# Adding a norm's beta in ScalarE's copy of the turned rows, in a four-engine transformer kernel

## The edit

In 39 norms, POOL's step `n1` now only scales, and leaves the result in Y. PE turns Y instead of X, and ACT adds beta in its copy: after the turn beta is one number for each partition, which `activation` takes as its bias. For the later addition POOL adds beta to the rows in a step of its own, `beta`, which comes later in its list. Where Y is written anew (`ff` on ACT, `z` on DVE), that write waits for POOL's `beta`. The betas as columns come from a new step at the start, `betas`: PE turns five of the rows, ACT copies a column of each. It is PE's first step. The lists of all engines are written anew, most of them with few places exchanged; PE's has 42 steps with fillings, 88 fillings in all, where it had 30 and 73.

```diff
+BETAS = ["n1_b", "n2_b", "e6_b", "e7_b", "e8_b"]
...
     "PE": """
-        0.0.0 x@0; 0.0.1 x@1+8; 0.0.0 pq@0 pk@1; 0.0.3 x@2+5; 0.0.1 pq@3; 0.0.2 x@0; 0.0.0 first@1; 0.0.3 pv@2; 0.0.0
+        0.1.0 betas@0; 0.0.0 x@1 pq@1; 0.0.1 x@2+2; 0.0.0 pk@3; 0.0.1 pq@2; 0.0.2 x@4; 0.0.3 x@5+4; 0.0.0 first@3+3;
...
     "DVE": """
-        0.0.0 qm; 0.0.1 qm; 0.0.2 qm; 0.0.3 qm; 0.0.0 qf nz; 0.0.1 qf; 0.0.0 lm lrow; 0.0.2 qf; 0.0.0 mx1 mx0; 0.1.0
-        split; 0.0.0 mx3; 0.0.3 qf; 0.0.2 nz; 0.0.1 nz; 0.0.0 mx2 nm; 0.0.3 nz; 0.0.2 lm; 0.0.1 lm; 0.0.0 mrow; 0.0.2
+        0.0.0 qm; 0.0.1 qm; 0.0.2 qm; 0.0.3 qm; 0.0.0 qf nz lm lrow; 0.0.2 qf; 0.0.1 qf; 0.0.0 mx0 mx1; 0.1.0 split;
+        0.0.3 qf; 0.0.0 mx2; 0.0.1 nz; 0.0.0 mx3; 0.0.2 nz; 0.0.0 nm; 0.0.3 nz; 0.0.1 lm; 0.0.2 lm; 0.0.0 mrow; 0.0.1
...
+        beta = sb("beta", [P, len(BETAS)])
...
                     elif name == "x1":
-                        once.wait_ge(*(vec if a == 8 and section.group == GROUPS - 1 else pool).at("x1", a, s))
-                        turn(X[s], use)
+                        if a == 8 and section.group == GROUPS - 1:
+                            once.wait_ge(*vec.at("x1", a, s))
+                            turn(X[s], use)
+                        else:
+                            once.wait_ge(*pool.at("scaled", "x1", a, s))
+                            turn(Y[s], use)
+                    elif name == "betas":
+                        once.wait_ge(*row_in.at())
+                        t = room(*use)
+                        for k, beta_row in enumerate(BETAS):
+                            mm = pe.transpose(t[:, 96 * k:96 * k + 128], rowb(beta_row), K32("ident"))
+                        mm.then_inc(*banks.full(*use))
...
+                    elif name == "betas":
+                        move(beta[:], full.rearrange("p (k c) -> p k c", c=96)[:, :, 0], use, *use)
+                    elif name == "x1" and not (a == 8 and section.group == GROUPS - 1):
+                        k = BETAS.index(f"n{a}_b" if a < 3 else f"e{a}_b")
+                        once.wait_ge(*operand.at("betas", 1, 0, ago=section.group))
+                        move(xf[s][:], full, use, *use, f=ACT.Identity, bias=beta[:, k:k + 1])
...
                     elif name == "ff":
+                        if not (a == 8 and section.group == GROUPS - 1):
+                            once.wait_ge(*pool.at("x1", a, s))
...
                     elif name == "z":
+                        once.wait_ge(*pool.at("x1", a, s))
...
-                def affine(name, *tag):
+                def scale(*tag):
 
                     s = tag[-1]
                     once.wait_ge(*vec.at("scaled", *tag))
                     once.wait_ge(*pool.at("rstd", *tag))
+                    g_.tensor_tensor(Y[s][:], Y[s][:], rstd[lane(tag)][:].unsqueeze(2).broadcast_to((P, NT, 128)),
+                                     ALU.mult).then_inc(*pool.mark("scaled", *tag))
+
+                def add_beta(name, *tag):
+
+                    s = tag[-1]
                     if section.group == 0:
                         once.wait_ge(*row_in.at())
-                    g_.tensor_tensor(X[s][:], Y[s][:], rstd[lane(tag)][:].unsqueeze(2).broadcast_to((P, NT, 128)),
-                                     ALU.mult).then_inc(*pool.mark("scaled", *tag))
                     once.wait_ge(*pool.at("scaled", *tag))
-                    g_.tensor_tensor(X[s][:], X[s][:], rowb(name + "_b").unsqueeze(1).broadcast_to((P, NT, 128)),
+                    g_.tensor_tensor(X[s][:], Y[s][:], rowb(name + "_b").unsqueeze(1).broadcast_to((P, NT, 128)),
                                      ALU.add).then_inc(*pool.mark(*tag))
...
                     elif name == "n1":
                         if not (a == 8 and section.group == GROUPS - 1):
-                            affine(f"n{a}" if a < 3 else f"e{a}", "x1", a, s)
+                            scale("x1", a, s)
+                    elif name == "beta":
+                        add_beta(f"n{a}" if a < 3 else f"e{a}", "x1", a, s)
```

More of the change, by code:

```diff
@@ L58 @@
[L58 to L67, removed]
@@ L173 @@
-        1.8.2 x1@0+8 ff@0; 1.8.3 x1@1+2 ff@0+4
+        0.1.0 betas@0; 0.0.0 x@1 pq@1; 0.0.1 x@2+2; 0.0.0 pk@3; 0.0.1 pq@2; 0.0.2 x@4; 0.0.3 x@5+4; 0.0.0 first@3+3;
+        0.0.3 pv@2; 0.0.0 length@3; 0.0.2 pq@0; 0.0.0 maskrow@1; 0.0.3 pq@3; 0.0.0 A0@23 pv@2; 0.0.3 pk@0; 0.0.2 pk@1;
+        0.0.1 pk@4; 0.0.2 first@5+4; 0.0.1 pv@0; 0.0.2 pv@1; 0.0.0 A1@13; 0.0.1 first@1+5 length@4+6; 0.0.3 first@0;
+        0.0.2 length@1; 0.0.0 maxrow@5+1; 0.0.1 maskrow@0+1; 0.0.2 maskrow@1; 0.0.3 length@4; 0.0.0 B0@13+2; 0.0.2
@@ new lines @@
+        A0@02; 0.0.1 A0@31; 0.0.3 maskrow@4; 0.0.1 A1@03; 0.0.0 v0@5 v1 B1@13; 0.0.1 maxrow@5; 0.0.0 t0@0; 0.0.3
+        A0@21; 0.0.0 v2@0 v3; 0.0.2 A1@31; 0.0.1 B0@02; 0.0.0 t1@6; 0.0.2 maxrow@7+1; 0.0.1 B1@12 v0@6 v1; 0.0.3
+        A1@01; 0.0.1 v2@7 v3 t0@6; 0.0.2 B0@02; 0.1.0 x1@7; 0.0.3 maxrow@2; 0.0.1 t1@3; 0.0.2 v0@0; 0.1.0 kv@1 pq@6
+        pv@1 pk@3; 0.0.2 v1; 0.0.3 B0@23; 0.0.2 t0@0; 0.1.0 first@1; 0.0.3 B1@13; 0.1.1 x1@0; 0.1.0 length@1; 0.0.3
+        v0@4 v1 v2@1; 0.1.1 kv@0; 0.1.0 maskrow@5; 0.1.1 pq@2 pk@0; 0.1.0 A0@23; 0.1.1 pv@2; 0.0.3 t0@0; 0.3.0 ctx@3;
@@ new lines @@
+        0.0.3 v3; 0.1.0 A1@23; 0.0.2 B1@10; 0.5.0 ksum@6; 0.0.3 t1@7; 0.2.1 kv@4; 0.2.0 kv@5; 0.1.0 maxrow@6; 0.0.2
+        v2@2 v3; 0.1.0 B0@03; 0.0.2 t1@4; 0.5.0 pv@5; 0.1.0 B1@01; 0.1.3 x1@4; 0.1.0 v0@5 v1; 0.1.1 first@2; 0.1.0
+        v2@3 v3; 0.5.1 ksum@0; 0.1.2 x1@1; 0.1.0 t0@4; 0.2.0 pv@3; 0.1.3 kv@1; 0.1.1 length@2; 0.1.2 pq@5; 0.1.3 pq@0
+        pv@1; 0.1.2 kv@2; 0.1.3 pk@3; 0.1.1 maskrow@0; 0.5.2 ksum@4+2; 0.2.0 pk@5; 0.1.1 A0@03; 0.1.2 pv@2; 0.1.3
+        first@3; 0.1.1 A1@02; 0.1.2 pk@2; 0.1.3 length@3; 0.1.0 t1@6; 0.2.2 kv@7; 0.1.3 maskrow@3; 0.3.1 ctx@0; 0.5.3
@@ new lines @@
+        ksum@1; 0.1.2 first@2; 0.1.1 maxrow@0; 0.5.1 pv@1; 0.1.2 length@0; 0.5.0 maskrow@7; 0.1.1 B0@12 B1@02; 0.1.2
+        maskrow@2; 0.1.1 v0@3 v1; 0.1.2 A0@23; 0.2.1 pk@2; 0.1.1 t0@3 v2@0 v3; 0.1.2 A1@23; 0.2.1 pv@1; 0.5.1
+        maskrow@0; 0.1.1 t1@2; 0.2.3 kv@3; 0.2.0 x1@6; 0.3.3 ctx@7; 0.3.2 ctx@1; 0.1.2 maxrow@3; 0.2.0 fc1@6; 0.1.2
+        B0@12; 0.2.0 fc2@1; 0.1.2 B1@32 v0@0 v1; 0.1.3 A0@12; 0.5.2 pv@6; 0.1.2 t0@7; 0.1.3 A1@01; 0.1.2 v2@6 v3;
+        0.2.2 pk@7; 0.1.2 t1@6; 0.5.3 pv@4; 0.5.2 maskrow@5; 0.2.1 x1@7; 0.2.2 pv@0; 0.2.1 fc1@1+1; 0.2.0 q@4+1; 0.2.1
@@ new lines @@
+        fc2@0+2; 0.1.3 maxrow@1; 0.2.0 pq@2; 0.1.3 B0@23+2; 0.2.2 x1@1+3; 0.2.0 A0@12 A1@32; 0.1.3 v0@0 v1 t0@0; 0.2.2
+        fc1@1; 0.1.3 B1@23; 0.2.2 fc2@0; 0.2.0 maxrow@1; 0.1.3 v2@2; 0.2.3 pk@3; 0.2.0 B0@23; 0.1.3 v3; 0.2.3 pv@1;
+        0.1.3 t1@0; 0.2.0 B1@13; 0.2.1 q@1; 0.2.0 v0@0 v1 v2@2; 0.5.3 maskrow@3; 0.2.0 v3 t0@0; 0.2.1 pq@1; 0.2.0
+        t1@2; 0.3.0 o@0+3; 0.2.1 A0@12; 0.2.2 q@1; 0.3.0 wo@0; 0.2.1 A1@23; 0.2.2 pq@1; 0.2.3 x1@2 fc1@2; 0.2.1
+        maxrow@1; 0.2.2 A0@23; 0.3.0 x@0; 0.2.3 fc2@2; 0.3.0 up0@3; 0.2.1 B0@03; 0.3.0 up1@4 up2@3; 0.2.2 A1@30; 0.2.1
@@ new lines @@
+        x@1+1; 0.7.0 v0@2 v1@3; 0.7.1 ff@0; 0.6.3 pv@1 pq@0 pk@2; 0.7.2 x1@1; 0.6.3 ksum@3; 0.7.1 x@4+2; 0.6.3
+        maskrow@3; 0.7.2 ff@1; 0.7.1 ksum@0; 0.6.3 A0@1; 0.7.1 pk@4 pq@1; 0.7.2 x@5; 0.6.3 maxrow@0; 0.7.1 maskrow@2
+        pv@3; 0.7.2 ksum@4; 0.6.3 B0@0; 0.7.1 A0@1; 0.7.2 maskrow@4; 0.8.0 x1@5; 0.7.2 pk@6; 0.6.3 v0@7 v1@5; 0.7.1
+        maxrow@4; 0.7.2 pq@6 pv@7 A0@0; 0.7.1 B0@1; 0.8.0 ff@4; 1.0.0 x@5; 0.7.2 maxrow@0; 0.7.1 v0@1 v1@4; 1.0.0
+        pv@0; 0.7.3 x1@1; 1.0.0 pq@2; 0.7.2 B0@2; 0.7.3 ff@3; 1.0.0 pk@2; 0.7.2 v0@3 v1@0; 0.7.3 x@1+1; 1.0.0 first@2;
@@ new lines @@
+        0.7.3 pv@1 ksum@0; 1.0.0 length@2; 0.8.1 x1@3; 0.7.3 pq@4 pk@5 maskrow@3; 0.8.1 ff@0; 1.0.1 x@1; 1.0.0
+        maskrow@2; 0.7.3 A0@2+1; 1.0.1 pv@3; 1.0.0 A0@03; 1.0.1 pq@2; 0.7.3 maxrow@3; 0.8.2 x1@4; 1.0.1 pk@5; 1.0.0
+        A1@03; 0.7.3 B0@1; 1.0.1 first@0; 0.8.2 ff@1; 1.0.2 x@0; 1.0.0 maxrow@2; 1.0.1 length@3; 0.7.3 v0@4 v1@1;
+        1.0.0 B0@13; 1.0.2 pq@0; 1.0.1 maskrow@1; 1.0.0 B1@21; 1.0.1 A0@30; 1.0.0 v0@4 v1; 1.0.2 pk@5; 1.0.1 A1@13;
+        0.8.3 x1@4; 1.0.0 t0@0 v2@1 v3; 1.0.2 first@4; 1.0.1 maxrow@1; 1.0.0 t1@5; 1.0.2 pv@2 length@3; 0.8.3 ff@4;
@@ new lines @@
+        1.0.3 x@3; 1.0.2 maskrow@5; 1.0.1 B0@03; 1.0.2 A0@21; 1.0.3 pq@6 pk@7 pv@0; 1.0.1 B1@12; 1.0.3 first@1; 1.0.1
+        v0@0; 1.0.3 length@1; 1.0.2 A1@23; 1.0.3 maskrow@1; 1.1.0 kv@2; 1.0.1 v2@3 v3; 1.1.0 x1@2 pk@1; 1.0.3 A0@13;
+        1.0.2 maxrow@4+1; 1.0.1 v1; 1.1.0 pq@1; 1.0.1 t0@0 t1@2; 1.0.2 B0@23 B1@01; 1.0.3 A1@32; 1.0.2 v0@0; 1.1.0
+        first@1; 1.0.2 v1 v2@2 v3; 1.0.3 maxrow@3; 1.1.0 length@0; 1.1.1 x1@1; 1.0.2 t0@4 t1@2; 1.1.1 pq@1 kv@3; 1.0.3
+        B0@23; 1.1.1 pv@1; 1.1.0 maskrow@0; 1.0.3 B1@13 v0@4 v1 v2@5+1; 1.1.0 A0@01; 1.0.3 v3; 1.1.0 pv@4 A1@03; 1.2.0
@@ new lines @@
+        kv@5; 1.0.3 t1@2; 1.1.2 x1@3; 1.1.1 pk@4; 1.0.3 t0@5; 1.1.2 pq@3; 1.3.0 ctx@6; 1.1.0 maxrow@4; 1.1.1 first@7;
```

(89 more changed lines are left out.)

386 lines of the change are left out of this document (136 added, 250 removed).

## The program it belongs to

```python
# block 0, norms n1 and n2
x1 = _layernorm(x + z, ln1_g, ln1_b)            # (x - m) / sqrt(v + EPS) * g + b
z = _mha(x1, context, Wq2, Wk2, Wv2, mask1, causal=False)
x2 = _layernorm(x1 + z, ln2_g, ln2_b)
z = jnp.maximum(x2 @ fc1_w.T + fc1_b, 0.0) * mask0
z = (z @ fc2_w.T + fc2_b) * mask0
return _layernorm(x2 + z, ln3_g, ln3_b)
# block 3, norms e6, e7 and e8
for i in range(L):
    enc = _mha_layer(q, k, v, Wq[i], bq[i], Wk[i], bk[i], Wv[i], bv[i], gamma[i], beta[i])  # ends in a norm
    enc = jax.nn.leaky_relu(enc @ Wff[i] + bff[i], negative_slope=0.2) + enc
    q, k, v = (enc, enc, enc)
```

## Baseline

| | |
|---|---|
| time before, median of 3 | 972.04 us (971.81 to 972.45) |
| profiled execution | 969.08 us, its span 967.1 us |
| PE, PEld busy | 891.9 us (92%), 650.9 us (67%) |
| DVE busy | 791.3 us (82%) |
| ACT busy | 603.8 us (62%) |
| POOL busy | 321.0 us (33%) |
| chain that ended last | PE 43%, DVE 43%, ACT 6%, POOL 3% |

### One profiled run, no edit

The page is one execution under the profiler, slowest core; times in us unless marked ns, Lnnn a source line. Parts: engine busy times, 40 slices in busy tenths (PEclk is TensorE's granted clock), DMA queues, the critical chain, the costliest instruction groups (busy, mean ns, idle before and its releaser), DMA issues.

```text
span 967.1 us, 41172 instructions
## 1 busy us (share of the span) xinstructions
PE 891.9 (92%) x18598; PEld 650.9 (67%) x18598; DVE 791.3 (82%) x2202; ACT 603.8 (62%) x890; POOL 321.0 (33%) x389
## 2 busy tenths in 40 slices
...
DMA packets 13729, 13.63 MB, mean 14 GB/s; under 512 B 618, under 2 KB 13171, under 8 KB 13299
## 3 DMA queue, kind: packets, MB, share of 16 engines
...
## 4 chain that ended last, share of the span: by engine, by line
PE 43%; DVE 43%; ACT 6%; POOL 3%; issue 2%; DMA 1%; SPq 1%; POOLq 0%; DVEq 0%; ACTq 0%
DVE mx L1421 11%; PE pair L731 9%; PE pair L804 5%; PE pair L969 4%; DVE stats L1144 4%; PE pair L718 4%; PE pair L988 3%; DVE Y L1167 3%; PE pair L964 3%; PE pair L837 3%; DVE Y L1154 2%; DVE X L1299 2%; ACT PT L1065 2%; PE pair L946 2%; PE pair L1002 2%
## 5 line engine op out<-in xcount | busy, mean ns | idle before, releaser
L1065 ACT ACTIVATE PT<-pair 128x1024 f32<-128x1024 f32 x184 | 182.1, 1026 | 99.1 <-PE pair L969 71.1
L1421 DVE TENSOR_REDUCE mx<-pair 128x16 f32<-128x1024 f32 x184 | 217.6, 1215 | 31.0 <-PE pair L969 22.9
L731 PE MATMUL pair<-xf,W_all 128*128 128x512 f32 x336 | 173.4, 620 | 2.5 <-ACT xf L1031 1.6
L1449 POOL TENSOR_SCALAR ve<-mv 128x4 f32<-128x4 f32 x64 | 16.7, 261 | 444.2 <-DVE mv L1147 432.3
L969 PE MATMUL pair<-KQ 32*128 32x128 f32 (+1 forms) x3840 | 117.8, 252 | 6.0 <-ACT PT L1065 3.2
L969 PEld LDWEIGHTS pair<-KQ 32*128 32x128 f32 (+1 forms) x3840 | 106.8, 156 | 24.1 <-ACT PT L1065 4.5
L1031 ACT ACTIVATE KQ<-pair,c 128x512 f32<-128x512 f32 x160 | 100.7, 692 | 22.2 <-PE pair L731 21.7
L1031 ACT ACTIVATE KQ<-pair,cols 128x512 f32<-128x512 f32 x120 | 81.7, 693 | 41.5 <-PE pair L731 40.9
L1031 ACT ACTIVATE V<-pair 64x512 f32<-64x512 f32 x128 | 79.5, 621 | 42.9 <-PE pair L837 41.1
L988 PE MATMUL pair<-PT,V 128*32 128x64 f32 x5120 | 92.9, 222 | 3.7 <-DVE mx L1421 2.4
L988 PEld LDWEIGHTS pair<-PT,V 128*32 128x32 f32 x5120 | 77.0, 110 | 22.2 <-issue 5.5
...
## 6 DMA issues: line engine op xcount, KB each, us to landing
...
row<-rows SPq DMA_DIRECT2D x1, 1024.0 KB, 6.1
...
```

The lines of the kernel that those rows point to most:

```text
L731: pe.matmul(t[:, 0:TOK], W(name), src[:], start=True, stop=True).then_inc(*banks.full(*use))
L1065: act.activation(PT[:, place, :], banks.of("B", a, s, v)[:], ACT.Exp, scale=float((D // (2 * PAIRS[a])) ** -0.5)).then_inc(*banks.drain((" ...
L1421: dve.tensor_reduce(dst, banks.of("A", a, s, v)[:].rearrange("p (u m t) -> p u m t", u=2, t=S), AX.X, ALU.max).then_inc(*banks.drain(("A", ...
```

## Measured

Change in run time: +0.64%.

The changed kernel took 978.62 us (median, 975.82 to 978.99) where the kernel before took 971.92 us beside it: a ratio of 1.0064, 95% interval 1.0043 to 1.0085. It is slower, by 6.7 us between the two medians and by 6.2 us by the ratio. The profiled execution took 975.82 us, its span is 973.7 us.

What follows compares the result with a forecast made beforehand. The prediction took TensorE as 92% busy, GpSimd not as the bound, and VectorE as 96% busy from 50 to 150 us. It summed 972 + 9 (late start) - 4 (return) = 977 us, range 970 to 983, slower at 0.84.

Steps and rivals of the forecast that it cites:

- The main cause: Start of TensorE's list: the new beta-turning step waits for the row constants and holds up everything, 12 us of delay.
- When the rows land: Transfer of the row constants at the start: issued at 10.12 us, lands 6.1 us later, at about 16.2 us.
- How much of the late start is absorbed ahead of the first score maxima: VectorE's first score maximum, before at 19.36 us: 3.2 us of fillings absorb part, so it comes 9 to 10 us later.
- How much of it reaches the end: VectorE, 96% busy from 50 to 150 us, can't catch up there, so 9 us of the late start is carried.
- What the change gives back: Path from scale to transpose: beta's addition leaves it; with the slightly different order this returns 4 us.
- ScalarE's copy: ACT's copy after the turn: adds beta at hardly more than its present time.
- The sum: Whole kernel: 972 us before, plus 9 us for the late start, minus 4 us returned, gives 977 us.
- the return: Norm path and order: the 4 us subtracted for beta's addition leaving the path and the slightly different order.
- the start's term: Start of the kernel: the 9 us added for TensorE's late first step.
- The way to the other side: Whole kernel: late start mostly absorbed (5 us left), norm chains and order give back 9 us, 968 us; a small chance.

## Review

### Why the forecast was right

**The main cause.** The kernel is slower because its new first step on TensorE waits until the row constants have landed, and TensorE works through its list in order. Its first matmul starts at 15.88 us instead of 4.32 us, and nothing behind it can pass. The step alone costs 10.4 us, give or take 3: with the five betas loaded as columns instead, so that the step is gone and order and arithmetic stay, the kernel took 965.76 us, 4.3 us faster than the kernel before, where the changed kernel is 6.7 us slower than it. From the other side, the wait alone, put into the kernel before, cost 9.5 us (ratio 1.0098, 1.0068 to 1.0128). The Trainium skill, in "TensorE: Matmul & The Clock Gate", says in Part 3 that matmuls start and end strictly in program order, and in Part 2 that only weight loads are pulled ahead; by that rule the wait holds up the whole list, and the trace agrees, with no matmul and no weight load before 15.88 us.

**When the rows land.** The prediction put this at about 16.2 us, from the issue at 10.12 us and 6.1 us to landing. It was 15.88 us. This step held.

**How much of the late start is absorbed ahead of the first score maxima.** This step was mis-sized. The prediction said that the 3.2 us of fillings behind the first transposes would absorb part, so that the maxima come 9 to 10 us later than at 19.36 us. They came 12.75 us later in the changed kernel, and 11.87 us later with the wait alone. A filling is an instruction in the list and not a wait: it bridged the time to the next x, but with that x there it takes its time nevertheless (3.62 us with the wait alone). What can be absorbed when a start moves is idle time. There was hardly any of it before the first maxima: TensorE was busy for 15.6 of the 15.7 us from its start to 20 us.

**How much of it reaches the end.** The prediction carried 9 us to the end. The ratios say 10.4 us for the step and 9.5 us for the wait alone, each with some 3 us to either side, so they don't tell these from 9 us. The traces say more: between the changed kernel and the one with the columns loaded the same instructions of VectorE lie 12.3 to 13.0 us apart from 19 to 648 us. Not only is nothing caught up while VectorE is 96% busy, as the prediction argued, but nothing is caught up later either. The distance falls to 9.7 us at the end in two places, by 1.4 and by 1.7 us, and there the kernel with the columns loaded had a granted clock of 0.66 (645 to 650 us) and 0.83 (950 to 960 us), while the changed one had 1.00 around the same steps.

**What the change gives back.** The prediction gave 4 us for the shorter path of a norm together with the new order, starting from the 4.0 us that TensorE's weight loads waited for POOL's addition of beta. The kernel with both and without the new step was 4.3 us faster than before. So the size was right, but the reason held only in part. Alone, the arithmetic in the old order brought 3.7 us (ratio 0.9943 to 0.9979) and the order with the old arithmetic 2.2 us (0.9965 to 0.9996); with these intervals it stays open whether the two add up. Of the waits for the addition, 4.2 us with the 0.2 us of matmuls, the new arithmetic took away 2.3 us. 1.7 us of the rest is one weight load that was idle after the addition had ended, so the prediction read it wrongly as a wait for it. What else the 3.7 us are is not shown. A part of it can be the clock: the kernels with the new arithmetic alone and with the new order alone had mean granted clocks of 0.9909 and 0.9915 where the kernel before had 0.9879. By the 0.7 us for each 0.001 of clock that the last section finds, this is worth some 2.1 and 2.5 us, an estimate, and at equal clock the order alone would bring nothing. Whether the new lists bring the higher clock was not tested. The prediction also counted 39 norms where the change acts on 36; no term of its sum used that number.

**ScalarE's copy.** The prediction took it as hardly longer. It takes 687 ns with beta and 597 ns without, 90 ns more, off the critical work: ScalarE is busy for 62% of the span in both kernels. The Trainium skill, in "ScalarE: Activation LUTs", under "What ACT_TABLE_LOAD costs", states that each operand given as one number for each partition adds about 93 ns; the trace agrees with 90 ns.

**The sum.** 972 + 9 - 4 = 977 us was forecast and 978.62 us was measured. With the wait as measured by itself and the return as measured without the step it is 971.92 + 9.5 - 4.3 = 977.1 us. (The 10.4 us can't test the sum, since it was taken from the changed kernel itself.) That the forecast came within 1.6 us is partly luck: the start's term was short, by 1.4 us by the ratios and by 3.5 us by the traces, and the return had the right size for a reason that is shown for 2.3 us of it. The direction rests on the mechanism and is not luck. The way to the other side, in which the late start is mostly absorbed, did not occur: a start that was 11.03 us late with the wait alone cost 9.5 us at the end.
